# Turning weight pieces and x tiles by DMA transposes in the up pass of a fused feed-forward block

## The chip, the cores and the metric

The kernel runs on the 8 cores of one Trainium2 chip. Each core computes one of the 8 sequences of the batch (2048 tokens of 1024 numbers) and quantises all weights for itself; no core waits for another. The metric is the device time of the slowest core, in microseconds (us), as the median of several runs.

## The reference, cut to what matters

The layer is a macaron: half a feed-forward block, an attention block, half the same feed-forward block again. Every linear layer of the feed-forward block rounds both its operands to a 4-bit grid, in blocks of 16 along the contracted dimension.

```
def fp4_quant_dequant(x):          # blocks of 16 along the last dim
    scale = max(|block|) / 6;  q = GRID[searchsorted(MID, |x| / scale)] * sign(x) * scale
def ffn(x):
    gate = quant(x) @ quant(w_gate).T        # 2048x1024 @ 1024x2816
    up   = quant(x) @ quant(w_up).T
    h    = silu(gate) * up
    return quant(h) @ quant(w_down).T        # 2048x2816 @ 2816x1024
x = x + 0.5 * ffn(layernorm(x))
x = x + attention(layernorm(x))
x = x + 0.5 * ffn(layernorm(x))
```

Blocks lie along the contracted dimension, so a tile is quantised with its rows on the partitions and has to be turned (transposed in blocks of 128x128) before TensorE can contract it.

## The kernel before, in words

The first feed-forward block runs in an up pass (gate and up matrices, to about 485 us) and a down pass; attention and the second feed-forward block follow. The change is in the up pass alone.

**The work of the up pass.** Weights come in 68 pieces (`WPIECES`), 128 rows by 1024 or 768 columns, first the gate and up rows by chunk (six chunks of 512 or 256 output columns), then w_down. A piece is loaded in float32 (`wl`, five buffers), gets its block maxima and inverses on VectorE (`block_inverse`), is scaled on GpSimd, rounded by two ScalarE passes (`lower_round`) and put on the grid in bf16 by VectorE (`grid_w`, into `wq`, three buffers). An x tile (16 of them, 128 tokens) goes the same way: statistics, normalisation, scaling, rounding, and `grid_x` into `xq0`, of which there is **one** buffer. Then piece and tile are turned: TensorE transposes eight 128x128 blocks into a PSUM bank (`turn0`, L560) and ScalarE copies the bank to its place (`w_out`, L985, into the chunk's weights `Wc` or into `Wd0`; L1002 into `xqT0[t]`).

A unit is one x tile times one chunk: 8 matmuls for gate and 8 for up (L586), then SiLU on ScalarE, then the product `make_h` on VectorE (L1317) into one of four `hc` buffers, which SyncE's queue stores to DRAM (`s_h`). There are 96 units, in the order `GU`: the first 32 run chunks 0 and 1 over the tiles as these are made, the next 32 run chunks 2 and 3, the last 32 chunks 4 and 5.

**The order.** Every engine's program is written slot by slot. Unit n runs on TensorE in slot n+4, its `make_h` on VectorE in slot n+5. From tile 4 on, VectorE quantises tile t in slot 2t+2, just behind scaling tile t+1, and TensorE needs it in slot 2t+4. Engines run their programs in order, and wait on semaphores; SyncE's program issues all DMAs of this pass but four, on one hardware queue (q1). The four are issued by GpSimd at slots 10, 16, 22 and 28: DRAM-to-DRAM copies that cast an attention weight matrix (1024x1024) to bf16 (`s_a`, q0). They are called casts below.

In the second feed-forward block the same turning is already done by DMA transposes (L463 for x, L474 for h), from one SBUF tile to another.

Of the kernel before, what the change touches and what calls it, by code (L numbers as in the profile page):

```python
# [18 lines left out]
DK = DM // TILE  # L19
# [122 lines left out]
def build_program():  # L142
# [213 lines left out]

    def up_traffic(y):
# [17 lines left out]
        load_x(3)  # L375
        for s in range(SLOTS):
            if s == 70:
                for name, dst, src in (("p128t", p128t, dp128), ("mask4", mask4, dmask),
                                       ("cosr", cosr, dcos), ("sinr", sinr, dsin),
                                       ("gb", gb, dgb), ("bmask", bmask, dbmask)):  # L380
                    landed(y.dma_start(out=dst[:], in_=src), "ld_tables", name)
                S.same(("ld_tables", "bmask"), ("ld_tables",))
            t = XSTEP.get(s, -2)
            if t >= -1 and t + 5 < NT:
                y.wait_ge(*at("x_normed0", t + 1))
                load_x(t + 5)
# [22 lines left out]
            if FLUSH + 2 <= s < FLUSH + 5:  # L409
                if s == FLUSH + 2:  # L410
                    y.wait_ge(*at("w_quantised", NP - 1))
                    y.wait_ge(*at("turned0", TURN0[("w", NP - 1)]))
                load_h(y, s - FLUSH - 2)
# [150 lines left out]
    def up_tensor(t):  # L564
        for s in range(SLOTS):
            if XSTEP.get(s - 1, -1) >= 0:
                i = XSTEP[s - 1]
                t.wait_ge(*at("xq_made0", i))
                turn0(t, ("x", i), xq0, 0, 8)
            for i in grids_in(s - 1):  # L570
                t.wait_ge(*at("w_quantised", i))
                turn0(t, ("w", i), wq[i % 3], 0, WPIECES[i][3] // 128)
            n = s - LEAD
            if 0 <= n < NGU:
                i, c = GU[n]
                mw = CH[c][1]
                if i == 0:
                    for w in "gu":
                        t.wait_ge(*at("w_resident", last_piece(c, w)))
                if c == 0:  # L580
                    t.wait_ge(*at("turned_out0", TURN0[("x", i)]))
# [9 lines left out]
    def down_tensor(t):  # L591
# [24 lines left out]
    def turns0():  # L616

        out = []
        for s in range(SLOTS):
            if XSTEP.get(s - 1, -1) >= 0:  # L620
                out += [("x", XSTEP[s - 1])]
            out += [("w", i) for i in grids_in(s - 1)]
        return out + [("h", i, q) for i in range(NT) for q in range(3)]
# [345 lines left out]
    def up_scalar(s):  # L969
        def w_out(i):  # L970
            n, r, c, w = WPIECES[i]
            u = TURN0[("w", i)]
            if n == "d":
                dst = Wd0[:].rearrange("p (k q) -> p k q", q=DM)[
                    :, c // 128:(c + w) // 128, r * 128:(r + 1) * 128]
            else:
                ch = r // 4
                mw = CH[ch][1]
                dst = Wc[n][ch % 3][:, 0:DK * mw].rearrange("p (k q) -> p k q", q=mw)[
                    :, :, r % 4 * 128:(r % 4 + 1) * 128]  # L980
                if ch >= 3:
                    s.wait_ge(*at("gu0", NU[(NT - 1, ch - 3)]))
                    s.wait_ge(*at(f"st_c{n}{ch % 3}", ch - 3))
            s.wait_ge(*at("turned0", u))
            done(s.copy(dst, psT[u % 2][:, 0:w].rearrange("p (k q) -> p k q", q=128)),  # L985
                 "turned_out0", u)
            S.same(("turned_out0", u), ("w_resident", i))

        for k in range(SLOTS):
# [8 lines left out]
            if XSTEP.get(k - 1, -1) >= 0:  # L998
                i = XSTEP[k - 1]
                u = TURN0[("x", i)]  # L1000
                s.wait_ge(*at("turned0", u))
                done(s.copy(xqT0[i][:], psT[u % 2][:]), "turned_out0", u)  # L1002
# [12 lines left out]
            for i in grids_in(k - 1):  # L1015
                w_out(i)
# [371 lines left out]
    def statistics1(v, i):  # L1388
# [5 lines left out]
        done(v.bn_stats(z["st6"][:, 6:12], x[:, 512:1024]), "x_stats1", i)  # L1394
        v.wait_ge(*at("x_stats1", i))
# [75 lines left out]
    def attention_statistics(v, c):  # L1471
# [5 lines left out]
        done(v.bn_stats(a6[:, 6:12], x[:, 512:1024]), "a_stats", c)  # L1477
        v.wait_ge(*at("a_stats", c))
        done(v.bn_aggr(amv[:], a6[:]), "a_var", c)

    def attention_vector(v):
# [53 lines left out]
        def gate_o(c):  # L1535
# [9 lines left out]
            done(v.bn_stats(o6[:, 6:12], og[:, 512:1024]), "o_stats", c)  # L1545
            v.wait_ge(*at("o_stats", c))
# [93 lines left out]
    def inverse_root(g, mv, r, eps, tag, key):  # L1640

        done(g.tensor_scalar(r[:, 0:1], mv[:, 1:2], eps, None, ALU.add), tag + "_a", *key)  # L1642
        g.wait_ge(*at(tag + "_a", *key))
        done(g.tensor_tensor(r[:, 1:2], r[:, 0:1], mhalf[:], ALU.pow), tag + "_b", *key)
        done(g.tensor_scalar(r[:, 3:4], mv[:, 0:1], -1.0, None, ALU.mult), tag + "_c", *key)
        g.wait_ge(*at(tag + "_b", *key))
        g.wait_ge(*at(tag + "_c", *key))
# [117 lines left out]
```

## Time and profile before

| | |
|---|---|
| median of 3 runs (lowest, highest) | 1545.08 us (1540.67, 1552.39) |
| the profiled execution: its time / its span on the slowest core | 1543.0 us / 1541.5 us |
| busy over the span: TensorE, VectorE, ScalarE, GpSimd | 1335.9, 1118.4, 738.3, 347.6 us |
| of TensorE: turning weight pieces (L560, 528 transposes) | 45.7 us |
| DMA, mean | 217.89 MB, 141 GB/s |

The profile follows the slowest core. An engine's busy time says nothing of what a change in one stage is worth: the up pass alone has stretches that VectorE, the DMA queues and TensorE bound in turn, so the views are read by stretch of time. In rows of the timeline the first two numbers are start and duration in us, then engine, line and operation; a bracket at the end gives the idle time of that engine just before, and what ended it.

### The profile page before, as it was taken

Reading aid. Unit: us, or ns where it says so; the run is one execution under the profiler, and the core shown is the slowest. Engines: PE = TensorE matmul, PEld = TensorE weight load, DVE = VectorE, ACT = ScalarE, POOL = GpSimd, SP = SyncE. Lnnn points to the kernel's source line nnn. Section 1 sums busy time; section 2 is a strip of 40 time slices with the busy share of each in tenths; the row PEclk is TensorE's granted clock in tenths of the full one; section 3 lists DMA queues with packets and bytes.
Section 4 is the critical chain, followed back from the end, with each engine's and each line's share of the span. In section 5 each row is a group of like instructions: output and inputs, shape, how many; then the busy total and the mean of one; then the engine's idle time right before and its main releaser. Section 6 shows DMA issues by size and latency. Waiting matters only on the chain.

```text
span 1541.5 us, 25511 instructions; the slowest of 8 cores (1525.8 to 1541.5 us)
## 1 busy us (share of the span) xinstructions
PE 1335.9 (87%) x8328; PEld 723.4 (47%) x8328; DVE 1118.4 (73%) x1518; ACT 738.3 (48%) x934; POOL 347.6 (23%) x365
## 2 busy tenths in 40 slices
PE   0465889999896999897999999967999999999995
PEld 0232334555553544455665666633444444444442
DVE  7985886888756999925667776645778778778772
ACT  5684555888743655524555555533233232233320
POOL 5541222665522232301122221110000000000000
PEclk9978999999997999998999999989999999999998
DMA  6459897687852589714232231174331421322211
GB/s 198 144 172 198 174 166 226 181 255 248 260 187 84 200 270 314 263 69 144 93 121 105 112 127 56 56 250 156 89 74 54 98 62 53 98 62 61 77 49 46
DMA packets 115489, 217.89 MB, mean 141 GB/s; under 512 B 68064, under 2 KB 70368, under 8 KB 110368
## 3 DMA queue, kind: packets, MB, share of 16 engines
q1 hardware_dynamic: 114816, 207.62, 42.5%
q0 software_dynamic: 544, 8.65, 4.7%
q8 instruction: 69, 1.13, 0.3%
q14 instruction: 60, 0.49, 0.1%
HBM read 143.89 MB, written 73.92 MB: 141 GB/s over the span
## 4 chain that ended last, share of the span: by engine, by line
PE 59%; DVE 20%; DMA 8%; issue 7%; ACT 2%; DVEq 1%; SPq 1%; POOL 0%; ACTq 0%; POOLq 0%
PE psd L666 10%; PE psg L650 10%; PE psu L650 10%; PE psP L716 6%; DMA s_h<-hc 6%; PE psg L586 5%; PE psu L586 5%; PE psP L737 4%; PE psd L610 3%; DVE bmh L1252 3%; DVE hq L1270 2%; DVE wbm L1252 2%; PE psP L830 2%; PE psT L560 2%; DVE wq L1270 1%
## 5 line engine op out<-in xcount | busy, mean ns | idle before, releaser
L1609 POOL TENSOR_TENSOR wl<-wl,wiv 128x1024 f32<-128x1024 f32 (+1 forms) x68 | 175.3, 2577 | 145.5 <-DVE wiv L1258 145.5
L586 PE MATMUL psg<-Wcg,xqT 128*128 128x512 bf16 (+1 forms) x768 | 178.8, 378 | 6.5 <-DVE hc L1317 4.2
L650 PE MATMUL psg<-Wg,xqT 128*128 128x512 bf16 (+1 forms) x768 | 169.7, 364 | 7.0 <-DVE hB L1422 2.9
L586 PE MATMUL psu<-Wcu,xqT 128*128 128x512 bf16 (+1 forms) x768 | 172.6, 369 | 0.0
L650 PE MATMUL psu<-Wu,xqT 128*128 128x512 bf16 (+1 forms) x768 | 169.3, 364 | 0.0
L666 PE MATMUL psd<-Wd,hqT 128*128 128x512 bf16 x704 | 156.4, 382 | 11.3 <-DMA hqT<-hqB 11.3
L610 PE MATMUL psd<-Wd,hqT 128*128 128x512 bf16 x704 | 159.5, 383 | 0.0
L1085 ACT ACTIVATE sg<-psg 128x512 f32<-128x512 f32 x96 | 53.5, 559 | 197.4 <-PE psg L650 195.9
L560 PE MATMUL psT<-ident,wq 128*128 128x128 bf16 x528 | 45.7, 236 | 95.2 <-DVE wq L1270 68.8
L650 PEld LDWEIGHTS psg<-Wg,xqT 128*128 128x128 bf16 x768 | 75.3, 98 | 85.3 <-issue 9.3
L586 PEld LDWEIGHTS psu<-Wcu,xqT 128*128 128x128 bf16 x768 | 77.0, 100 | 81.6 <-issue 6.8
L666 PEld LDWEIGHTS psd<-Wd,hqT 128*128 128x128 bf16 x704 | 69.2, 98 | 95.8 <-issue 14.0
L650 PEld LDWEIGHTS psu<-Wu,xqT 128*128 128x128 bf16 x768 | 75.6, 98 | 78.7 <-issue 3.1
L586 PEld LDWEIGHTS psg<-Wcg,xqT 128*128 128x128 bf16 x768 | 74.8, 101 | 76.7 <-issue 18.5
L1642 POOL TENSOR_SCALAR rs<-mv 128x1 f32<-128x1 f32 x32 | 6.8, 214 | 459.2 <-DVE mv L1396 377.9
L610 PEld LDWEIGHTS psd<-Wd,hqT 128*128 128x128 bf16 x704 | 68.3, 99 | 78.0 <-issue 3.6
L1317 DVE TENSOR_TENSOR hc<-sg,psu 128x512 f32<-128x512 f32 x96 | 60.6, 636 | 60.6 <-ACT sg L996 21.8
L1516 DVE TENSOR_TENSOR sTm<-psC,mask 128x512 bf16<-128x512 f32 x64 | 41.2, 686 | 67.2 <-PE psC L779 66.9
L560 PEld LDWEIGHTS psT<-ident,wq 128*128 128x128 bf16 x528 | 37.3, 105 | 111.3 <-issue 102.4
L1609 POOL TENSOR_TENSOR hin<-hin,ivh0B 128x1280 f32<-128x1280 f32 x16 | 53.4, 3340 | 159.0 <-DVE ivh0B L1258 159.0
L1270 DVE SCALAR_TENSOR_TENSOR wq<-wl,wsh 128x1024 bf16<-128x1024 bf16 (+1 forms) x68 | 82.0, 1205 | 9.2 <-ACT wl L961 9.1
L1252 DVE TENSOR_REDUCE wbm<-wl 128x64 f32<-128x1024 f32 (+1 forms) x68 | 80.3, 1181 | 10.9 <-DMA wl<-wdown 6.9
(133 smaller groups left out, 2402.7 us busy)
## 6 DMA issues: line engine op xcount, KB each, us to landing
hin<-s_h SPq DMA_DIRECT2D x16, 1408.0 KB, 9.9
s_h<-hc SPq DMA_DIRECT2D x80, 256.0 KB, 5.5
xin<-x SPq DMA_DIRECT2D x32, 512.0 KB, 8.9
wl<-wgate SPq DMA_DIRECT2D x22, 512.0 KB, 4.4
wl<-wup SPq DMA_DIRECT2D x22, 512.0 KB, 4.5
wl<-wdown SPq DMA_DIRECT2D x16, 512.0 KB, 5.1
s_x<-xin SPq DMA_DIRECT2D x16, 512.0 KB, 7.6
xl<-s_x SPq DMA_DIRECT2D x16, 512.0 KB, 7.3
```

The costliest lines, as they stand in the source:

```text
L560: m = t.transpose(psT[u % 2][:, s * 128:(s + 1) * 128], src[:, (s0 + s) * 128:(s0 + s + 1) * 128], ident[:])
L586: m = t.matmul(ps[n % 3][:, 0:mw], xqT0[i][:, kk * 128:(kk + 1) * 128], Wc[w][c % 3][:, kk * mw:(kk + 1) * mw], start=(kk == 0), stop=(kk ...
L610: m = t.matmul(ps[:, hf * 512:(hf + 1) * 512], hqT0[i % 2][:, kk * 128:(kk + 1) * 128], Wd0[:, kk * DM + hf * 512:kk * DM + (hf + 1) * 512 ...
L650: m = t.matmul(ps[n % 2][:, 0:mw], xT[:, kk * 128:(kk + 1) * 128], z["W" + w][:, DK * m0 + kk * mw:DK * m0 + (kk + 1) * mw], start=(kk == ...
L666: m = t.matmul(psd1[:, hf * 512:(hf + 1) * 512], z["hqT"][:, kk * 128:(kk + 1) * 128], z["Wd"][:, kk * DM + hf * 512:kk * DM + (hf + 1) * ...
L716: m = t.matmul(ps[:, e * 256:(e + 1) * 256], aw[n][:, kk * DM + m_ * 128:kk * DM + (m_ + 1) * 128], xnT[g % 2][:, kk * GTOK:(kk + 1) * GTO ...
L737: m = t.matmul(ps[:], xnT[g % 2][:, kk * GTOK + j * 128:kk * GTOK + (j + 1) * 128], aw["v"][:, kk * DM + hf * 512:kk * DM + (hf + 1) * 512 ...
L1085: done(s.activation(z["sg"][n % 2][:, 0:mw], psg1[n % 2][:, 0:mw], AF.Silu), f"silu{f}", n)
L1252: done(v.tensor_reduce(bm[:, 0:nb], wb(src), AX.X, ALU.max, apply_absolute_value=True), tag + "_max", *key)
L1270: done(v.scalar_tensor_tensor(wb(dst), low[:, :, :, 0], P_64, over16(sh, nb), ALU.mult, ALU.mult), tag + "_quantised", *key)
L1317: done(v.tensor_tensor(hc[n % 4][:, 0:mw], sg0[n % 2][:, 0:mw], psu0[n % 3][:, 0:mw], ALU.mult), "h_made0", n)
L1609: done(g.tensor_tensor(wb(x), wb(x), over16(iv, nb), ALU.mult), scaled or name + "_scaled", *key)
```

## The change: what it does, and the diff

All 84 turns of the up pass (68 pieces, 16 x tiles) leave TensorE and ScalarE. SyncE issues a DMA transpose for each instead (`turn_w`, `turn_x`), at the head of the slot after the one in which VectorE made the tile. Who waited for the turn or the copy now waits for the landing of that DMA: TensorE for its weights and x tiles, SyncE for the store of a chunk's weights, and VectorE before it writes `wq` (three pieces later) or `xq0` (the next tile) again. The down pass turns its h tiles on TensorE as before. The rest of the diff gives some semaphores on VectorE and GpSimd common names.

```
+    def w_landed(e, c, n):
+        last = last_piece(c, n)
+        for i in range(last - CH[c][1] // TILE + 1, last + 1):
+            e.wait_ge(*at(f"w_turned{i % 8}", i))
...
+        def turn_w(i):
...
+            y.wait_ge(*at("w_quantised", i))
+            landed(y.dma_start_transpose(out=out, in_=wq[i % 3][:, 0:w]), f"w_turned{i % 8}", i)
+
+        def turn_x(t):
+            y.wait_ge(*at("xq_made0", t))
+            landed(y.dma_start_transpose(out=by_block(xqT0[t][:]), in_=xq0[:]),
+                   f"x0_turned_{t % 4}", t)
+
         for s in range(SLOTS):
+            if XSTEP.get(s - 1, -1) >= 0:
+                turn_x(XSTEP[s - 1])
+            for i in grids_in(s - 1):
+                turn_w(i)
...
     def up_tensor(t):
         for s in range(SLOTS):
-            if XSTEP.get(s - 1, -1) >= 0:
-                i = XSTEP[s - 1]
-                t.wait_ge(*at("xq_made0", i))
-                turn0(t, ("x", i), xq0, 0, 8)
-            for i in grids_in(s - 1):
-                t.wait_ge(*at("w_quantised", i))
-                turn0(t, ("w", i), wq[i % 3], 0, WPIECES[i][3] // 128)
...
                 if c == 0:
-                    t.wait_ge(*at("turned_out0", TURN0[("x", i)]))
+                    t.wait_ge(*at(f"x0_turned_{i % 4}", i))
...
     def up_scalar(s):
-        def w_out(i):
...
-                done(s.copy(xqT0[i][:], psT[u % 2][:]), "turned_out0", u)
...
         def grid_x(i):
             v.wait_ge(*at("x0_rounded", i))
             if i >= 1:
-                v.wait_ge(*at("turned0", TURN0[("x", i - 1)]))
+                v.wait_ge(*at(f"x0_turned_{(i - 1) % 4}", i - 1))
...
         def grid_w(i):
             v.wait_ge(*at("w_rounded", i))
             if i >= 3:
-                v.wait_ge(*at("turned0", TURN0[("w", i - 3)]))
+                v.wait_ge(*at(f"w_turned{(i - 3) % 8}", i - 3))
```

SyncE's program around slots 14 to 18, before (`xin` are loads of x tiles, 512 KB each, `s_h` stores of `hc`, `wl` loads of pieces):

```order
L359 DMA xin_3<-x 128x1024 [waits x_normed0]
L403 DMA s_h<-hc 128x512 [waits h_made0] x2
L359 DMA xin_0<-x 128x1024 [waits x_normed0]
L403 DMA s_h<-hc 128x512 [waits h_made0]
L363 DMA wl<-wgate 128x1024 [waits w_quantised]
L403 DMA s_h<-hc 128x512 [waits h_made0]
L359 DMA xin_1<-x 128x1024 [waits x_normed0]
```

and after:

```order
L364 DMA xin_3<-x 128x1024 [waits x_normed0]
L433 DMA s_h<-hc 128x512 [waits h_made0]
L399 DMA_TRANSPOSE xqT_6<-xq 128x8x128 [waits x0_quantised]
L433 DMA s_h<-hc 128x512 [waits h_made0]
L364 DMA xin_0<-x 128x1024 [waits x_normed0]
L433 DMA s_h<-hc 128x512 [waits h_made0]
L399 DMA_TRANSPOSE xqT_7<-xq 128x8x128 [waits x0_quantised]
L368 DMA wl<-wgate 128x1024 [waits w_quantised]
L433 DMA s_h<-hc 128x512 [waits h_made0]
L395 DMA_TRANSPOSE Wcg<-wq 128x8x128 [waits w_quantised]
L364 DMA xin_1<-x 128x1024 [waits x_normed0]
```

The turns of x tiles 6 and 7 now stand in this queue, that of tile 7 behind an x load and a store.

VectorE's program in slot 18, before: tile 9 is scaled (`bmx0` to `xn0_1`), then tile 8 is put on the grid (`xq0`), then a `make_h`:

```order
L1252 TENSOR_REDUCE bmx0<-xn0_1 128x64 [waits x_normed0,x0_scaled]
L1255 TENSOR_SCALAR shx0_1<-bmx0 128x64 [waits x0_max]
L1258 RECIPROCAL ivx0<-shx0_1 128x64 [waits x0_sh]
L1264 SCALAR_TENSOR_TENSOR xn0_1<-xn0_1,ivx0 128x1024 [waits x0_inv]
L1270 SCALAR_TENSOR_TENSOR xq0<-xn0_0,shx0_0 128x1024 [waits x0_rounded,turned0]
L1317 TENSOR_TENSOR hc1<-sg0_1,psu0_1 128x512 [waits silu0,gu0,st_h1]
```

and after:

```order
L1245 TENSOR_REDUCE bmx0<-xn0_1 128x64 [waits x_normed0,x0_scaled]
L1248 TENSOR_SCALAR shx0_1<-bmx0 128x64 [waits block_max]
L1251 RECIPROCAL ivx0<-shx0_1 128x64 [waits block_sh]
L1257 SCALAR_TENSOR_TENSOR xn0_1<-xn0_1,ivx0 128x1024 [waits x0_inv]
L1263 SCALAR_TENSOR_TENSOR xq0<-xn0_0,shx0_0 128x1024 [waits x0_rounded,x0_turned_3]
L1310 TENSOR_TENSOR hc1<-sg0_1,psu0_1 128x512 [waits silu0,gu0,st_h1]
```

Nothing moved on this engine, but the wait of tile 8's grid was for TensorE's turn of tile 7 (`turned0`) and is now for the landing of tile 7's DMA (`x0_turned_3`).

## Rows read from the trace of the kernel before

**Rows 1.** Busy us of each engine by stretch, TensorE's clock, DMA share, GB/s.

```profile
0.00:117.00 117.00, 44.98 (x264) 24.81 (x265) 93.96 (x130) 77.89 (x77) 61.32 (x54) 0.93 0.55 175
117.00:247.00 130.00, 97.62 (x533) 46.01 (x532) 94.18 (x132) 66.32 (x75) 28.54 (x47) 0.93 0.92 177
247.00:372.00 125.00, 125.00 (x743) 63.27 (x742) 106.91 (x146) 100.94 (x116) 72.79 (x29) 1.00 0.74 233
```

**Rows 2.** Timeline of TensorE in chunk 2: one unit, a turn, the next unit.

```profile
296.22 1.89 PE L586 MATMUL psg<-Wcg,xqT 128*128 128x512 bf16 x8
...
299.67 0.61 PE L560 MATMUL psT<-ident,wq 128*128 128x128 bf16 x8
300.12 1.89 PE L586 MATMUL psg<-Wcg,xqT 128*128 128x512 bf16 x8
```

**Rows 3.** Timeline of VectorE: the block maxima of two pieces that follow each other.

```profile
297.56 1.21 DVE L1252 TENSOR_REDUCE wbm<-wl 128x64 f32<-128x1024 f32 x1
...
301.31 1.22 DVE L1252 TENSOR_REDUCE wbm<-wl 128x64 f32<-128x1024 f32 x1
```

**Rows 4.** Timeline of VectorE: its longest wait for ScalarE in the first 117 us.

```profile
82.59 1.23 DVE L1270 SCALAR_TENSOR_TENSOR wq<-wl,wsh 128x1024 bf16<-128x1024 bf16 x1 [3.43 <-ACT wl L961]
```

**Rows 5.** DMA transposes of x tiles, second block: us to landing; queue q1, window 1138:1140.

```profile
xqT<-xq SPq DMA_TRANSPOSE x15, 2.8
...
q1 hardware_dynamic: 668, 0.17, 37.3%
```

**Rows 6.** Timeline of GpSimd: the issues of the four casts.

```profile
117.20 0.64 POOL L1619 DMA_DIRECT2D s_aq<-wq  x1
...
157.79 0.62 POOL L1619 DMA_DIRECT2D s_ak<-wk  x1 [0.22 <-issue]
...
191.38 0.62 POOL L1619 DMA_DIRECT2D s_av<-wv  x1
...
221.05 0.62 POOL L1619 DMA_DIRECT2D s_ao<-wo  x1 [0.21 <-issue]
```

**Rows 7.** DMA issues: the casts, KB each and us from issue to landing.

```profile
s_aq<-wq POOLq DMA_DIRECT2D x1, 2048.0 KB, 27.7
s_ak<-wk POOLq DMA_DIRECT2D x1, 2048.0 KB, 23.8
s_av<-wv POOLq DMA_DIRECT2D x1, 2048.0 KB, 24.7
s_ao<-wo POOLq DMA_DIRECT2D x1, 2048.0 KB, 21.2
```

**Rows 8.** DMA queues (packets, MB, share): two lines 159:180, then 182:185.

```profile
q0 software_dynamic: 65, 2.10, 91.7%
q1 hardware_dynamic: 36, 0.15, 3.2%
...
q1 hardware_dynamic: 451, 1.16, 102.2%
```

**Rows 9.** Timeline of VectorE: tiles 5, 7, 8 and 11 are put on the grid.

```profile
129.76 1.22 DVE L1270 SCALAR_TENSOR_TENSOR xq<-xn,shx 128x1024 bf16<-128x1024 bf16 x1
...
162.63 1.22 DVE L1270 SCALAR_TENSOR_TENSOR xq<-xn,shx 128x1024 bf16<-128x1024 bf16 x1
...
173.09 1.22 DVE L1270 SCALAR_TENSOR_TENSOR xq<-xn,shx 128x1024 bf16<-128x1024 bf16 x1
...
202.52 1.22 DVE L1270 SCALAR_TENSOR_TENSOR xq<-xn,shx 128x1024 bf16<-128x1024 bf16 x1
```

**Rows 10.** Timeline of VectorE: its waits for a stored `hc` in casts 1 and 3.

```profile
143.11 0.69 DVE L1317 TENSOR_TENSOR hc<-sg,psu 128x512 f32<-128x512 f32 x1 [12.13 <-DMA s_h<-hc]
...
216.83 0.69 DVE L1317 TENSOR_TENSOR hc<-sg,psu 128x512 f32<-128x512 f32 x1 [2.61 <-DMA s_h<-hc]
```

**Rows 11.** Timeline of TensorE: matmuls after the first cast; the first of chunk 2.

```profile
149.58 3.62 PE L586 MATMUL psg<-Wcg,xqT 128*128 128x512 bf16 x8
...
247.31 1.89 PE L586 MATMUL psg<-Wcg,xqT 128*128 128x512 bf16 x8
```

More of the change, by code:

```diff
@@ L375, in up_traffic @@
         load_x(3)
+        def turn_w(i):
+            n, r, c, w = WPIECES[i]
+            if n == "d":
+                out = Wd0[:].rearrange("p (k q) -> p k q", q=DM)[
+                    :, c // 128:(c + w) // 128, r * 128:(r + 1) * 128]
+            else:
+                ch = r // 4
+                mw = CH[ch][1]
+                out = Wc[n][ch % 3][:, 0:DK * mw].rearrange("p (k q) -> p k q", q=mw)[
+                    :, :, r % 4 * 128:(r % 4 + 1) * 128]
+                if ch >= 3:
+                    y.wait_ge(*at("gu0", NU[(NT - 1, ch - 3)]))
+                    y.wait_ge(*at(f"st_c{n}{ch % 3}", ch - 3))
+            y.wait_ge(*at("w_quantised", i))
[4 more added lines that the diff above has]
+                   f"x0_turned_{t % 4}", t)
         for s in range(SLOTS):
+            if XSTEP.get(s - 1, -1) >= 0:
+                turn_x(XSTEP[s - 1])
+            for i in grids_in(s - 1):
+                turn_w(i)
             if s == 70:
@@ L410, in up_traffic @@
                 if s == FLUSH + 2:
-                    y.wait_ge(*at("w_quantised", NP - 1))
-                    y.wait_ge(*at("turned0", TURN0[("w", NP - 1)]))
+                    for i in range(NP - 8, NP):
+                        y.wait_ge(*at(f"w_turned{i % 8}", i))
                 load_h(y, s - FLUSH - 2)
@@ L600, in down_tensor @@
             if i == 0:
-                t.wait_ge(*at("w_resident", NP - 1))
+                for j in range(NP - 8, NP):
+                    t.wait_ge(*at(f"w_turned{j % 8}", j))
                 t.wait_ge(*at("h_made0", NGU - 1))
@@ L616, in turns0 @@
     def turns0():
[L618 to L623, printed above, removed]
+        return [("h", i, q) for i in range(NT) for q in range(3)]
     def x_turn1(t, i):
@@ L969, in up_scalar @@
     def up_scalar(s):
-        def w_out(i):
[L971 to L987, printed above, removed]
         for k in range(SLOTS):
@@ L997, in up_scalar @@
                      "silu0", n)
[L998 to L1001, printed above, removed]
-                done(s.copy(xqT0[i][:], psT[u % 2][:]), "turned_out0", u)
             if k in XROUND:
@@ L1252, in block_inverse @@
         done(v.tensor_reduce(bm[:, 0:nb], wb(src), AX.X, ALU.max, apply_absolute_value=True),
-             tag + "_max", *key)
-        v.wait_ge(*at(tag + "_max", *key))
+             "block_max", tag, *key)
+        v.wait_ge(*at("block_max", tag, *key))
         done(v.tensor_scalar(sh[:, 0:nb], bm[:, 0:nb], HSC, HMIN, ALU.mult, ALU.max),
-             tag + "_sh", *key)
-        v.wait_ge(*at(tag + "_sh", *key))
+             "block_sh", tag, *key)
+        v.wait_ge(*at("block_sh", tag, *key))
         done(v.reciprocal(iv[:, 0:nb], sh[:, 0:nb]), tag + "_inv", *key)
@@ L1286, in statistics @@
             v.bn_stats(st6[:, 0:6], xin0[i % 4][:, 0:512])
-            done(v.bn_stats(st6[:, 6:12], xin0[i % 4][:, 512:1024]), "x_stats0", i)
-            v.wait_ge(*at("x_stats0", i))
+            done(v.bn_stats(st6[:, 6:12], xin0[i % 4][:, 512:1024]), "stats", "x0", i)
+            v.wait_ge(*at("stats", "x0", i))
             done(v.bn_aggr(mv0[:], st6[:]), "x_var0", i)
@@ L1393, in statistics1 @@
         v.bn_stats(z["st6"][:, 0:6], x[:, 0:512])
-        done(v.bn_stats(z["st6"][:, 6:12], x[:, 512:1024]), "x_stats1", i)
-        v.wait_ge(*at("x_stats1", i))
+        done(v.bn_stats(z["st6"][:, 6:12], x[:, 512:1024]), "stats", "x1", i)
+        v.wait_ge(*at("stats", "x1", i))
         done(v.bn_aggr(z["mv"][:], z["st6"][:]), "x_var1", i)
@@ L1476, in attention_statistics @@
         v.bn_stats(a6[:, 0:6], x[:, 0:512])
-        done(v.bn_stats(a6[:, 6:12], x[:, 512:1024]), "a_stats", c)
-        v.wait_ge(*at("a_stats", c))
+        done(v.bn_stats(a6[:, 6:12], x[:, 512:1024]), "stats", "a", c)
+        v.wait_ge(*at("stats", "a", c))
         done(v.bn_aggr(amv[:], a6[:]), "a_var", c)
@@ L1544, in gate_o @@
             v.bn_stats(o6[:, 0:6], og[:, 0:512])
-            done(v.bn_stats(o6[:, 6:12], og[:, 512:1024]), "o_stats", c)
-            v.wait_ge(*at("o_stats", c))
+            done(v.bn_stats(o6[:, 6:12], og[:, 512:1024]), "stats", "o", c)
+            v.wait_ge(*at("stats", "o", c))
             done(v.bn_aggr(omv[:], o6[:]), "o_var", c)
@@ L1640, in inverse_root @@
     def inverse_root(g, mv, r, eps, tag, key):
[L1642 to L1647, printed above, removed]
+        done(g.tensor_scalar(r[:, 0:1], mv[:, 1:2], eps, None, ALU.add), "var_eps", tag, *key)
+        g.wait_ge(*at("var_eps", tag, *key))
+        done(g.tensor_tensor(r[:, 1:2], r[:, 0:1], mhalf[:], ALU.pow), "inv_std", tag, *key)
+        done(g.tensor_scalar(r[:, 3:4], mv[:, 0:1], -1.0, None, ALU.mult), "neg_mean", tag, *key)
+        g.wait_ge(*at("inv_std", tag, *key))
+        g.wait_ge(*at("neg_mean", tag, *key))
         done(g.tensor_tensor(r[:, 2:3], r[:, 3:4], r[:, 1:2], ALU.mult), tag, *key)
```

6 lines of the change are left out of this document (2 added, 4 removed).

## The prediction, as it was made

> **What bounds the kernel now.** I first cut the up pass into stretches by busy time [rows 1]. Only 247 to 372 us (chunks 2 and 3) is bound by TensorE: it is busy for all 125 us. Up to 117 us VectorE is (94 of 117 us), quantising pieces. From 117 to 247 us nobody is busy throughout, and the DMA share is the highest of all, 0.92, at only 177 GB/s. A queue that is full and moves little is waiting for something, so I read that stretch queue by queue.
>
> In it lie the four casts [rows 6], each of which takes 21 to 28 us to land [rows 7]. Between 159 and 180 us, inside the second cast, the cast's queue moves 65 packets, and the hardware queue, which carries every other DMA of the pass, moves 36 packets, 0.15 MB, in 21 us. As soon as the cast is done the same queue moves 451 packets, 1.16 MB, in 3 us [rows 8]. So **during a cast the hardware queue stands still**. Loads prefetched by several tiles and four `hc` buffers hide this today: VectorE waits 12.1 us for a stored `hc` in the first cast and 2.6 us in the third [rows 10]. The second cast's wait is short and left out; the fourth's is contained in the start of chunk 2, which is compared as a whole below.
>
> **The change, part by part.** The sum is made against the profiled execution's own 1543.0 us (1.5 us more than its span; 2.1 us below the median, 1545.08).
>
> *x tiles in a cast.* A turn lands 2.8 us after its issue where the queue is empty [rows 5], more than a turn and a copy on the engines; but that has nearly a slot of cover, and VectorE, not TensorE, sets the pace there. What counts is a turn issued inside a cast. A cast is issued from GpSimd's program at slots 10, 16, 22 and 28. SyncE issues tile t's turn after slot 2t+2, so the turns of tiles 4, 7, 10 and 13 come inside a cast (tile 7's grid starts 4.8 us after the second cast's issue [rows 6, 9], and its turn goes out after grid and `make_h`, some 7 us after), and in the queue behind an x load of 512 KB and a store of 256 KB. The 0.15 MB that gets through does not even empty what stands ahead. I therefore take it that these four turns land only when the cast is over. The queue then moves 0.39 MB per us [rows 8], so the 0.77 MB ahead takes 2.0 us; the turn itself needs about 1.2 us of the queue (0.17 MB in 37.3% of 2 us is 0.23 MB per us, 0.26 MB to move) [rows 5]. As the queue wakes about 1.6 us before the cast's own landing (180 against 157.79 + 23.8 = 181.6 us), the turn lands about 2 us after the cast.
>
> TensorE stops at the unit of that tile. VectorE stops at the grid of the next tile, since `xq0` is still being read, and everything in its program behind that stands too. SyncE can only issue what they release. Per cast:
>
> - Cast 1: turn lands at 117.2 + 27.7 + 2 = 146.9. VectorE reaches tile 5's grid at 129.8 [rows 9] and idles 17.1 us. That takes the place of the 12.1 us wait for `hc`: **+5.0**.
> - Cast 2: 157.8 + 23.8 + 2 = 183.6, against tile 8's grid at 173.1 [rows 9]: 10.5. In the next slot `make_h` waits for the unit that TensorE only now starts, and starts at its lower clock: after the pause behind cast 1 eight matmuls took 3.62 us where they take 1.89 at the full clock [rows 2, 11], that is 1.2 instead of 2.4 GHz. I take 2 us for this: **+12.5**.
> - Cast 3: 191.4 + 24.7 + 2 = 218.1, against tile 11's grid at 202.5: 15.6, in place of the 2.6 us wait [rows 10]: **+13.0**. A piece on VectorE hides the cold start here.
> - Cast 4: 221.05 + 21.2 + 2 = 244.3. Behind it come the six units of tiles 13 to 15, 3.45 us each without turns (3.90 less 0.45 [rows 2]) and 1.9 us for the cold start: 22.6 us, so chunk 2 begins at 266.9 instead of 247.3 [rows 11]: **+19.6**.
>
> Together +50.1 us. From 247 us on TensorE bounds, so nothing gives this back.
>
> The Trainium skill (DMA: Bandwidth & Descriptors, section Queues, rings and completion order) says that a DMA engine goes round its queues packet by packet, and drains a whole packet, typically 9 to 17 descriptors and at most 64, before it changes. The trace shows about one record of the hardware queue for each engine in a round of the cast (36 records against 65 in 21 us); were 64 small records of a turn drained at once, a turn would get through inside a cast, which is a rival below.
>
> *Chunks 2 and 3.* 29 pieces were turned here, at 0.45 us of TensorE each [rows 2]: 13.1 us go, all on the bound. Late next is VectorE: a slot with a piece takes it 3.75 us [rows 3], so 29 such slots make 109 us, and TensorE alone needs 32 x 3.45 = 110. But the DMA queue is next to it: 0.74 of 125 us is 92 us [rows 1], and 29 turns at 1.2 us add 35, 127 in all for a stretch that would be 112 long. How much of this overlaps no row shows: if it adds up, the stretch is 2 us longer than now; if it overlaps, 13 shorter; with loads arriving late on top, 8 longer. I take **-5**, the middle.
>
> The Trainium skill (Advanced Engine Details and Errata, section X-Bar Transpose (TRN2)) expects 350 to 400 GB/s of DMA transposes, as fast as plain DMAs. By the trace one tile takes 1.2 us, 0.23 MB per us. By the page's figure the 29 turns would take an estimated 20 us instead of 35, the queue 112, and this term would be about -11 and the time 6 us lower.
>
> *The start.* ScalarE's copies delayed its rounding, for which VectorE once waited 3.4 us [rows 4]: **-3.4**. Against that `grid_w` now waits for the landing of the piece three before. In slot 2 three turns are issued together, behind the load that waits for the third quantised piece; VectorE has about 2 us of work before it needs the first of them. At 2.8 us to landing when idle [rows 5], and with a 512 KB load ahead, I take **+3** (1 to 6).
>
> *Chunks 4 and 5.* 16 pieces more leave TensorE (-7 at most), and 16 turns join a queue that delays loads already (+6 at most): **0**. 84 DMA issues on SyncE are hidden, since SyncE mostly waits for VectorE; the place where that cover is gone is the casts, counted above. The other ScalarE copies were off the path.
>
> Sum: 50.1 - 5 - 3.4 + 3 + 0 = 44.7. Forecast: 1543.0 + 44.7 = **1588 us**.
>
> **The rivals.**
>
> *Faster: the turns are early enough.* If the turns of a cast land before the queue freezes, or pass it, the x waits vanish and only the gains are left: 13 us in chunks 2 and 3, 3.4 at the start, some 4 us of shorter waits: 1543 - 20 = 1523. For it: 2.8 us to landing, and the share of 0.92 shows that some of the stretch is still used for moving. Against it: at a cast's start the turn stands at the end of a queue with 0.77 MB in it. It decides if a turn lands within about 8 us, the time until VectorE needs `xq0`. 7%.
>
> *Some casts spare their tile*, because a turn's 256-byte records pass in groups, or because one slips in ahead: half the loss, 1543 + 25 - 5 = 1563. For it: nothing in the trace shows a transpose beside a cast. Against it: 0.77 MB of plain transfers ahead. 12%.
>
> *The gains and losses nearly cancel*, with a delay of 15 us or less, around 1550. 6%.
>
> *Earlier tiles are caught too.* The turn of tile 6 (or 12) is issued some 3 us before cast 2 (or 4). If it misses the start, VectorE stops one tile earlier and about 10 us of its work, now beside the cast, falls behind it: 1598 for one, 1608 for both. For it: the queue is nearly full then. Against it: 2.8 us would just do. 25%.
>
> *The change doesn't do what it says*: pieces land in strided places (256 bytes in every 1 or 2 KB), and no row shows such a transpose. If it took twice as long, the queue would bound chunks 2 and 3: 92 + 70 = 162 us, +37, 1630. 5%; the forecast itself keeps 45%.
>
> **How the numbers follow.** The range takes in the forecast with its bounds (-8 and +13 in chunks 2 and 3, a few us at the start), the spared and the earlier tiles: 1560 to 1614; cancelling, faster and strided cases, 18%, stay out. What a measurement of this kernel can tell from no change is about 1%, 15 us. Slower by more: forecast, earlier tiles, spared casts and strides, 87%; within: 6%; faster: 7%.
>
> **What the profile after would show.** Right: four pauses of VectorE between 125 and 270 us, 10 to 18 us each, ended by a DMA on `xqT`, just after a cast's landing, at the grid of tiles 5, 8, 11 and 14; x turns there with 15 us or more to landing; chunk 2's first unit near 267 us and its 32 units in 112 to 125 us. Wrong: x turns that land in 3 to 6 us everywhere, or a chunk 2 and 3 stretch longer than 130 us with the DMA share at 1.

## The result, and the profile after

The changed kernel takes 1591.5 us (median of 4 runs, 1591.4 to 1592.8), the kernel before 1548.7 in the same comparison: a ratio of 1.028, 95% interval [1.023, 1.033]. The profiled execution took 1591.37 us, its span is 1589.8 us, 48.3 more than that of before. Medians here and below take in some disturbed executions, which the ratios leave out; experiments are therefore compared by ratio.

The page of the changed kernel: the span, TensorE's busy time, the DMA traffic and the chain of work by line.

```profile
span 1589.8 us, 24108 instructions; the slowest of 8 cores (1577.2 to 1589.8 us)
...
PE 1295.2 (81%) x7672; PEld 681.7 (43%) x7672; DVE 1117.6 (70%) x1518; ACT 664.0 (42%) x850; POOL 346.3 (22%) x365
...
DMA packets 202140, 239.32 MB, mean 151 GB/s; under 512 B 154720, under 2 KB 157024, under 8 KB 197024
...
PE psd L685 10%; PE psg L669 9%; PE psu L669 9%; PE psP L735 6%; DMA xqT<-xq 5%; PE psd L634 4%; PE psP L756 4%; SPq L395 3%; DVE wbm L1245 3%; DVE bmh L1245 2%; PE psg L609 2%; DVE hq L1263 2%; PE psu L609 2%; PE psP L849 2%; DVE wq L1263 1%
```

TensorE and ScalarE lost the work that the diff takes from them (TensorE was 1335.9 us busy, ScalarE 738.3), and it bought nothing. New in the chain are the landing of x turns (5%) and SyncE's issue of piece turns (L395, 3%).

The casts, by GpSimd's timeline, and their time to landing (compare [rows 6, 7]):

```profile
126.02 0.64 POOL L1612 DMA_DIRECT2D s_aq<-wq  x1
...
173.45 0.62 POOL L1612 DMA_DIRECT2D s_ak<-wk  x1 [0.22 <-issue]
...
215.62 0.62 POOL L1612 DMA_DIRECT2D s_av<-wv  x1
...
265.55 0.62 POOL L1612 DMA_DIRECT2D s_ao<-wo  x1 [0.21 <-issue]
```

```profile
s_aq<-wq POOLq DMA_DIRECT2D x1, 2048.0 KB, 26.2
...
s_ak<-wk POOLq DMA_DIRECT2D x1, 2048.0 KB, 21.9
...
s_av<-wv POOLq DMA_DIRECT2D x1, 2048.0 KB, 31.1
s_ao<-wo POOLq DMA_DIRECT2D x1, 2048.0 KB, 16.3
```

VectorE's timeline at the grids of tiles 2, 5, 8, 11 and 14. The bracket is its idle time just before.

```profile
83.88 1.23 DVE L1263 SCALAR_TENSOR_TENSOR xq<-xn,shx 128x1024 bf16<-128x1024 bf16 x1 [5.22 <-DMA xqT<-xq]
...
157.63 1.23 DVE L1263 SCALAR_TENSOR_TENSOR xq<-xn,shx 128x1024 bf16<-128x1024 bf16 x1 [17.59 <-DMA xqT<-xq]
...
196.84 1.23 DVE L1263 SCALAR_TENSOR_TENSOR xq<-xn,shx 128x1024 bf16<-128x1024 bf16 x1 [10.81 <-DMA xqT<-xq]
...
249.72 1.22 DVE L1263 SCALAR_TENSOR_TENSOR xq<-xn,shx 128x1024 bf16<-128x1024 bf16 x1 [24.45 <-DMA xqT<-xq]
...
283.55 1.23 DVE L1263 SCALAR_TENSOR_TENSOR xq<-xn,shx 128x1024 bf16<-128x1024 bf16 x1 [6.99 <-DMA xqT<-xq]
```

Four long pauses, one for each cast. Each ends 1.5 to 5.4 us after its cast has landed (issue and time to landing of the first, 126.02 + 26.2 = 152.2, against 157.6; 195.4 against 196.8; 246.7 against 249.7; 281.9 against 283.6). SyncE's timeline shows where the late turns stood (start, duration of the issue itself):

```profile
129.57 18.32 SPq L395 DMA_TRANSPOSE Wcg<-wq  x1
...
177.78 12.96 SPq L399 DMA_TRANSPOSE xqT<-xq  x1
...
220.15 24.64 SPq L399 DMA_TRANSPOSE xqT<-xq  x1
...
269.88 8.32 SPq L399 DMA_TRANSPOSE xqT<-xq  x1
```

`SPq` is SyncE's queue. Between the casts the issue of an x turn mostly takes 1.3 to 1.5 us. In the first cast a piece's turn holds SyncE for 18 us, and tile 4's turn, behind it in the program, is issued only at 152.45; in the other three the x turn's own issue is held. It looks as if the queue took no more; e11 below tests whether the delay needs this.

The stages are cut at the units that begin them. TensorE's timeline, three lines of before and three of after: the first unit of chunk 2, the first of chunk 4, the first matmul of the down pass.

```profile
254.21 1.89 PE L586 MATMUL psg<-Wcg,xqT 128*128 128x512 bf16 x8
...
377.34 1.89 PE L586 MATMUL psg<-Wcg,xqT 128*128 128x512 bf16 x8
...
496.54 5.93 PE L610 MATMUL psd<-Wd,hqT 128*128 128x512 bf16 x22
```

```profile
306.28 1.89 PE L609 MATMUL psg<-Wcg,xqT 128*128 128x512 bf16 x8
...
422.92 1.89 PE L609 MATMUL psg<-Wcg,xqT 128*128 128x512 bf16 x8
...
547.68 6.22 PE L634 MATMUL psd<-Wd,hqT 128*128 128x512 bf16 x22
```

Stage by stage, after less before, in us. The times in brackets and the column "measured" are those of the slowest core of each execution (core 1 before, core 0 after); the last column has the median of the eight cores after, less that of before.

| stage | predicted | measured | eight cores |
|---|---|---|---|
| start to the issue of cast 1 (117.20, now 126.02) | -0.4 | +8.8 | +10.2 |
| issue of cast 1 to that of cast 2 (40.59, now 47.43) | +5.0 | +6.8 | +8.3 |
| cast 2 to cast 3 (33.59, now 42.17) | +12.5 | +8.6 | +10.3 |
| cast 3 to cast 4 (29.67, now 49.93) | +13.0 | +20.3 | +13.0 |
| cast 4 to the first unit of chunk 2 (33.16, now 40.73) | +19.6 | +7.6 | +10.9 |
| chunks 2 and 3 (123.13, now 116.64) | -5 | -6.5 | -9.3 |
| chunks 4 and 5 (119.20, now 124.76) | 0 | +5.6 | +7.0 |
| the rest (1044.96, now 1042.12) | 0 | -2.8 | -2.1 |
| sum | +44.7 | +48.3 | +48.3 |

### The profile page after: what moved, and what is told of

It is laid out like the page before. It is cut to its first block, busy times and chain, and to the rows that moved or that the text cites. A ratio compares the mean times of both kernels' runs of the same rounds, so it can differ in the third digit from the quotient of the medians.

```text
span 1589.8 us, 24108 instructions; the slowest of 8 cores (1577.2 to 1589.8 us)
## 1 busy us (share of the span) xinstructions
PE 1295.2 (81%) x7672; PEld 681.7 (43%) x7672; DVE 1117.6 (70%) x1518; ACT 664.0 (42%) x850; POOL 346.3 (22%) x365
## 4 chain that ended last, share of the span: by engine, by line
PE 51%; DVE 21%; DMA 10%; issue 9%; SPq 5%; ACT 2%; DVEq 1%; POOL 1%; ACTq 0%; POOLq 0%
PE psd L685 10%; PE psg L669 9%; PE psu L669 9%; PE psP L735 6%; DMA xqT<-xq 5%; PE psd L634 4%; PE psP L756 4%; SPq L395 3%; DVE wbm L1245 3%; DVE bmh L1245 2%; PE psg L609 2%; DVE hq L1263 2%; PE psu L609 2%; PE psP L849 2%; DVE wq L1263 1%
## 5 line engine op out<-in xcount | busy, mean ns | idle before, releaser
L609 PE MATMUL psg<-Wcg,xqT 128*128 128x512 bf16 (+1 forms) x768 | 184.2, 387 | 205.1 <-DMA xqT<-xq 106.8
L1078 ACT ACTIVATE sg<-psg 128x512 f32<-128x512 f32 x96 | 53.5, 559 | 197.8 <-PE psg L669 196.9
L996 ACT ACTIVATE sg<-psg 128x512 f32<-128x512 f32 x96 | 52.4, 552 | 157.9 <-PE psg L609 153.8
L978 ACT ACTIVATE wl<-wl 128x1024 f32<-128x1024 f32 (+1 forms) x68 | 70.0, 1030 | 87.4 <-POOL wl L1602 87.4
L1245 DVE TENSOR_REDUCE wbm<-wl 128x64 f32<-128x1024 f32 (+1 forms) x68 | 80.3, 1181 | 10.8 <-DMA wl<-wdown 7.3
```

What stands on the lines that cost most here:

```text
L609: m = t.matmul(ps[n % 3][:, 0:mw], xqT0[i][:, kk * 128:(kk + 1) * 128], Wc[w][c % 3][:, kk * mw:(kk + 1) * mw], start=(kk == 0), stop=(kk ...
L978: done(s.activation(x, x, AF.Identity, scale=P_M64), name + "_lowered", *key)
L1078: done(s.activation(z["sg"][n % 2][:, 0:mw], psg1[n % 2][:, 0:mw], AF.Silu), f"silu{f}", n)
```

## The experiments

The theory behind the prediction: a cast stops the hardware queue, and x turns caught in it stop VectorE and TensorE. The rivals: the turns are slow in themselves or their bytes fill the queue; the pieces' turns cost it, not those of x; the order in SyncE's one queue does it, not the casts.

### x tiles alone, pieces alone

Turns of x by DMA and of pieces by TensorE, then the other way round:

```
 e1, on the kernel before:  + turn_x(XSTEP[s - 1]) in up_traffic;  - turn0(t, ("x", i), xq0, 0, 8)
 e2, on the changed kernel: - turn_x(XSTEP[s - 1]);  + turn0(t, ("x", i), xq0, 0, 8) and its copy
```

> Only the 16 x tiles are turned by DMA; the weight pieces stay on TensorE and ScalarE. Theory A (x turns are caught behind the four casts): nearly the whole loss stays, 1580 to 1600 us, with four pauses of VectorE ended by a DMA on xqT. Rival B (the 68 piece turns fill the hardware queue and delay everything): most of the loss goes, 1545 to 1560 us.

> Only the 68 weight pieces are turned by DMA; the x tiles stay on TensorE and ScalarE. Theory A: the loss is gone, and what is left is the gain in chunks 2 and 3 less some delay at the start and in the piece loads, 1530 to 1548 us. Rival B: most of the loss stays, 1570 us or more.

x alone: ratio 1.029 [1.024, 1.034], the whole loss, with pauses of 16.7, 10.6, 13.4 and 7.4 us and one of 7.2 at tile 2; cast 1 is issued at 127.68. VectorE's first long pause there:

```profile
157.19 1.23 DVE L1266 SCALAR_TENSOR_TENSOR xq<-xn,shx 128x1024 bf16<-128x1024 bf16 x1 [16.74 <-DMA xqT<-xq]
```

Pieces alone: 1.003 [1.000, 1.007]; cast 1 at 115.19. So the loss is that of the x turns, at the start too (+10.5 against -2.0). But pieces alone gain nothing either: the unit of tile 0 and chunk 5 begins at 376.32 (380.79 before), the down pass at 502.28 (496.54 before). On the slowest cores a lead of 4.5 us became a lag of 5.7 in chunks 4 and 5; by the medians of the eight cores a lead of 8.0 us at chunk 4 shrank to 1.3 at the down pass.

### The casts taken out of the up pass

```
-            if s in (10, 16, 22, 28):
-                n = "qkvo"[(s - 10) // 6]
-                landed(g.dma_start(out=s_a[n], in_=dw[n]), "st_a", n)
...                                   # in down_pool, ahead of scale_h0(g, k)
+            if k in (1, 4, 7, 10):
+                n = "qkvo"[(1, 4, 7, 10).index(k)]
+                landed(g.dma_start(out=s_a[n], in_=dw[n]), "st_a" + n, n)
```

> The changed kernel with the four casts moved from the up pass to the down pass (steps 1, 4, 7 and 10 of its loop, the attention weights loaded as each lands). Theory A: the four pauses of VectorE for xqT (17.6, 10.8, 24.5 and 7.0 us) vanish, about -55 us, to 1530 to 1545 us, plus what the casts cost in the down pass. Rival B (a fuller queue, not the casts): the x turns still land late, and the time stays above 1570 us.

> The kernel before, with the same move of the casts: the control for the third run. Theory A: the waits for a stored hc (12.1, 1.0, 2.6, 4.6 us) vanish, about -15 us, to 1525 to 1535 us, plus the same cost in the down pass, so the two kernels then differ by 15 us or less. Rival B: the difference between the two kernels stays near 40 us.

TensorE's timeline, first matmul of the down pass, in the changed kernel and in the kernel before with late casts:

```profile
489.35 6.27 PE L634 MATMUL psd<-Wd,hqT 128*128 128x512 bf16 x22
```

```profile
489.85 7.09 PE L610 MATMUL psd<-Wd,hqT 128*128 128x512 bf16 x22
```

The up pass of the changed kernel ends 58.3 us earlier than at 547.68, that of before 6.7 earlier than at 496.54, and they end together. By the medians of the eight cores the down pass begins at 485.1 and 486.8 us with late casts, and at 542.2 and 492.6 with the casts in the up pass. After 120 us the longest wait on `xqT` is 2.97 us on VectorE and 4.7 on TensorE. All of the 51 us that the up pass had lost hangs on the casts, and without them the turns' own time and bytes cost nothing on balance. Together with e1 and e2 these runs show the cause: the casts and the x turns, neither without the other.

Neither kernel became fast, as the down pass now costs both over 40 us more: ratios 1.023 [1.018, 1.029] and 1.026 [1.020, 1.032]. There a cast stops the loads of h, as the waits of the control between 500 and 900 us say (total, times, longest):

```profile
DVE bmh L1252 <- DMA hin<-s_h: 46.3, 6, 20.5
```

A cast delays whatever transfer someone waits for; the up pass of before hid most of it because its loads ran ahead and its turns used no queue.

### Shorter records in the casts

Each cast as two DMAs of 512 columns, so that its records carry 1 KB instead of 32 KB of the result:

```
+                for c in range(0, DM, 512):
+                    landed(g.dma_start(out=s_a[n][:, c:c + 512], in_=dw[n][:, c:c + 512]), "st_a", n)
```

> The changed kernel with each cast issued as two DMAs, of 512 columns each, so that the same bytes go in records of one row's half instead of long ones. Theory A with its reason (the hardware queue gets one record for each long record of a cast, and so stands still): x turns then land inside the casts, the four pauses shrink to a few us each, 1535 to 1555 us. Rival C (a cast stops the hardware queue whatever its records, by its bytes or by GpSimd's issue): no change or a longer standstill, 1580 us or more.

> The kernel before with the casts issued in the same halves: the control. Theory A: the waits for a stored hc (20 us in all) vanish, 1525 to 1538 us. Rival C: 1545 us or more.

Missed: the changed kernel gets worse, 1.039 [1.037, 1.041], with pauses of 22.6, 16.1, 17.6 and 15.0 us. The kernel before stays where it was, 1.000 [0.997, 1.002], though its casts now take 41 to 54 us. The queues of the changed kernel inside the first cast (142 to 143 us: packets, MB, share):

```profile
q0 software_dynamic: 108, 0.11, 72.9%
q1 hardware_dynamic: 108, 0.03, 28.5%
```

108 against 108: the two queues take turns record by record, whatever a record holds. The same queues from 145 to 150 us, and the time to landing of tile 4's turn, under way then:

```profile
q0 software_dynamic: 274, 0.27, 97.3%
q1 hardware_dynamic: 278, 0.07, 49.1%
...
xqT<-xq SPq DMA_TRANSPOSE x1, 22.9
```

274 records of 1 KB fill 97.3% of 16 engines for 5 us, so an engine is busy some 0.28 us with each. A turn has about 1050 records, 66 for each engine; one after each of 66 records of the cast makes an estimated 19 us, and the turn took 22.9. The theory had the ratio right, but not what a record of 1 KB costs, and there are now more than enough of them to last for a whole turn.

### A second buffer, and later stores

```
 e7: + xq0 = [A(f"xq0_{i}", DM, BF16) for i in range(2)]      # grid t waits for the turn of t - 2
 e8: + for c in [c for c in range(6) if n == max(NU[(0, c)], 4)]:   # chunk 0's stores of 1 MB, 4 slots later
```

> The changed kernel with two xq0 buffers, so that VectorE need not wait for a tile's turn before it writes the next. If the single buffer is what makes a late turn dear, most of the loss goes (1555 us or less). If TensorE's own wait for the tile is, VectorE only runs on to the make_h of that tile's unit, one slot later, and gains 2 to 6 us in each cast: 1570 to 1587 us. I expect the second.

> The changed kernel with the two stores of chunk 0's weights (1 MB each) issued four slots later, beside chunk 1's. For the start, 8.8 us later at the first cast's issue than before: if the turn of x tile 1 is late because it stands behind these two stores in the queue, VectorE's wait of 5.2 us for it goes and the first cast is issued 4 to 7 us earlier; if the turns themselves fill the queue, the wait stays. Of the whole time 0 to 6 us are gained, since the four pauses follow the casts.

With two buffers the ratio is 1.028 [1.026, 1.030]. Cast 1 is issued at 120.65, 5.4 us earlier, as tile 2's grid no longer waits; behind it nothing was gained. VectorE no longer waits at the grid but at the next product, which needs the unit of the same late tile:

```profile
158.03 0.69 DVE L1310 TENSOR_TENSOR hc<-sg,psu 128x512 f32<-128x512 f32 x1 [16.91 <-PE psu L609]
...
198.64 0.69 DVE L1310 TENSOR_TENSOR hc<-sg,psu 128x512 f32<-128x512 f32 x1 [15.08 <-PE psu L609]
```

The single `xq0` was not what cost in the casts; TensorE's own wait for the tile is enough. With the stores later the wait of 5.2 us at tile 2's grid is gone and cast 1 is issued at 122.74, 3.3 us earlier, but the pauses behind the casts are 23.3, 12.0, 17.1 and 11.2 us, and the ratio is 1.033 [1.032, 1.035]. Missed: what was gained ahead of the casts was lost behind them.

### Casts cut into four

```
+            if s in range(10, 42, 2):
+                n, r = "qkvo"[(s - 10) // 8], (s - 10) // 2 % 4 * 256
+                landed(g.dma_start(out=s_a[n][r:r + 256, :], in_=dw[n][r:r + 256, :]), "st_a", n)
```

> Each of the four casts of the changed kernel (1024 rows, issued at GpSimd's slots 10, 16, 22, 28) is issued as four casts of 256 rows, one in every second slot from 10 to 40; bytes and record size are unchanged, so each piece should stop the other queue's records for about a quarter of a whole cast, some 5 us, and then let the turns through. In the changed kernel a turn that lands about 26 us after its cast's issue shows as a pause of 17.6 us, so some 8 us of lateness are hidden. Theory (it is the length of one unbroken stop that costs, not the cast's bytes): no pause on xqT of over 5 us after 120 us, 1540 to 1560 us (32 to 52 under the changed kernel's 1591.5). Rival (the bytes of the casts or the many small records of the turns cost the time, however it is cut): the waits on xqT add up to the same 60 us in smaller pieces, 1580 to 1595 us. Between them: what is hidden per tile is less than a piece's stop, 1560 to 1580.

> The same division of the casts in the kernel before, where only the h stores and the loads of x and of weight pieces are on the queue that stops. Theory: the waits of 12.1 and 2.6 us for an h buffer go, 1528 to 1540 us against the 1542 to 1545 of the kernel before in these comparisons. Rival (as with the casts in 512 columns, the casts only take longer to land and the waits move): 1538 to 1548. If this run and the divided casts of the changed kernel come within 10 us of each other, the casts' unbroken stop was nearly all of what the change costs.

Missed, and the rival was right: 1.037 [1.035, 1.038]. The waits of the changed kernel from 110 to 300 us, and the first two of the six pauses:

```profile
PE psg L609 <- DMA xqT<-xq: 64.0, 7, 11.0
...
DVE xq L1263 <- DMA xqT<-xq: 51.7, 6, 9.4
```

```profile
146.58 1.23 DVE L1263 SCALAR_TENSOR_TENSOR xq<-xn,shx 128x1024 bf16<-128x1024 bf16 x1 [8.31 <-DMA xqT<-xq]
...
173.94 1.23 DVE L1263 SCALAR_TENSOR_TENSOR xq<-xn,shx 128x1024 bf16<-128x1024 bf16 x1 [9.42 <-DMA xqT<-xq]
```

A quarter takes some 10 us to land, not 5, and VectorE has about 6 us of work between the end of a caught tile's grid and the next grid: six pauses of 8 to 9.4 us for four of 7 to 24. In the kernel before the waits for `hc` go, but a wait of 15.3 us for a weight piece comes in their place. The profiled execution took 1545.9 us, against a median of 1541.0 without the division; its others spread up to 1559.8, so the ratio (1.012 [1.010, 1.014]) is no measure of what that wait costs. Cut into four, the casts are not hidden; smaller parts were not tried.

### A queue of its own for the x turns

ScalarE issues the x turns (on the kernel of e1, so that no turn is on SyncE's queue):

```
-            y.wait_ge(*at("xq_made0", t))
-            landed(y.dma_start_transpose(out=by_block(xqT0[t][:]), in_=xq0[:]),
...
+                s.wait_ge(*at("xq_made0", i))
+                landed(s.dma_start_transpose(out=by_block(xqT0[i][:]), in_=xq0[:]),
```

> The kernel with the x tiles alone turned by DMA (pieces on TensorE), whose four long pauses were 16.7, 10.6, 13.4 and 7.4 us (and 7.2 at tile 2, behind the two 1 MB stores) at 1590 us; here ScalarE issues the x turns, so that they have a queue of their own and nothing but turns stands in it. In that kernel the issue of a caught turn took 9.8 to 16.8 us on SyncE, which speaks for the order in SyncE's queue as the cause. Theory 1 (the DMA engines take records of the queues in turn, so a turn of 1048 records waits behind a cast's long records whichever hardware queue it is in; rows 8 have 65 records of the cast against 36 of the other queue in 21 us): the four pauses stay, 7 to 18 us each, only the one at tile 2 goes, 1580 to 1590 us. Theory 2 (the turn waits for its place behind the loads and stores of SyncE's queue): pauses of at most 3 us, 1540 to 1552 us. Between: a queue of its own takes a third record for two, pauses halve, 1560 to 1575.

Ratio 1.037 [1.035, 1.039]: dearer than either theory said, but in the first one's way. Tile 4's turn is issued in 1.23 us and nothing stands ahead of it; ScalarE's timeline, and the time to landing of that one issue:

```profile
125.97 1.23 ACTq L995 DMA_TRANSPOSE xqT<-xq  x1
```

```profile
xqT<-xq ACTq DMA_TRANSPOSE x1, 28.9
```

The queues inside the cast, 138 to 143 us, and after it, 148 to 153 us (q10 is the turns' queue):

```profile
q0 software_dynamic: 16, 0.52, 96.2%
q1 hardware_dynamic: 16, 0.06, 4.7%
q10 hardware_dynamic: 16, 0.00, 0.4%
...
q1 hardware_dynamic: 571, 1.51, 81.0%
q10 hardware_dynamic: 810, 0.20, 17.9%
```

There are 16 DMA engines. In 5 us inside the cast each serves one record of every queue: 32 KB for the cast, 256 bytes for the turn, which needs about 1050 of them. From 128 to 143 us the turn got 48 records; behind the cast, from 148 to 153 us, 810. So neither the order in SyncE's queue nor its held issue is needed for the delay: records taken in turn are enough. The pauses are 21.7, 15.1, 13.7 and 12.3 us. At the start the order does matter: with their own queue the turns cost tile 2's grid 1.9 us instead of 7.2, and cast 1 is issued at 121.06.

### Only the pieces of chunks 2 and 3

The kernel before, with pieces 25 to 53 turned by DMA:

```
+    BY_DMA = range(25, 54)
...
+            for i in grids_in(s - 1):
+                if i in BY_DMA:
+                    turn_w(i)
```

> The kernel before with only the weight pieces 25 to 53 turned by DMA (those whose turn falls into chunks 2 and 3, where TensorE is busy all the time); x tiles and all other pieces are turned by TensorE with ScalarE copies. No cast is under way then, and the crowded queue of chunks 4 and 5 has no turns added. Theory (the change's only gain is TensorE's time in chunks 2 and 3, 123.1 against 116.6 us, and it is lost in chunks 4 and 5 by the crowded queue, 119.2 against 124.8): the gain stays, 1534 to 1541 us, ratio 0.995 to 0.999, and the kernel beats both. Rival (chunks 4 and 5 wait for the last pieces of the down projection, whose loads set the end whatever comes earlier): the gain is given back there, ratio 0.999 to 1.004.

1537.5 us against 1541.4, ratio 0.9974 [0.9965, 0.9984]: a quarter of a per cent below the kernel before, little, but clear of the interval. TensorE's timeline: the first units of chunk 2 and of chunk 4, and the down pass:

```profile
252.86 1.89 PE L618 MATMUL psg<-Wcg,xqT 128*128 128x512 bf16 x8
...
366.58 1.89 PE L618 MATMUL psg<-Wcg,xqT 128*128 128x512 bf16 x8 [1.15 <-DVE hc L1353]
...
493.36 6.77 PE L642 MATMUL psd<-Wd,hqT 128*128 128x512 bf16 x22
```

Chunks 2 and 3 take 113.7 us (123.1 before, -9.4). But chunks 4 and 5 take 126.8 (119.2, +7.6), with all their turns on TensorE. The time came out as the theory said, the way was for the larger part the rival's: most of the lead is given back. Two waits of VectorE for loads of w_down lie in it; its timeline:

```profile
386.00 0.95 DVE L1285 TENSOR_REDUCE wbm<-wl 128x48 f32<-128x768 f32 x1 [4.03 <-DMA wl<-wdown]
...
395.78 1.22 DVE L1285 TENSOR_REDUCE wbm<-wl 128x64 f32<-128x1024 f32 x1 [2.93 <-DMA wl<-wdown]
```

But these loads are only a small part of the loss: the kernel before waits for the same two, 2.4 and 3.5 us. TensorE is 10.8 us ahead at the first unit of chunk 4, VectorE, whose grids it then waits for, only 7.3 (378.32 against 385.59 at the piece ahead of the first wait), and after the second wait 4.5 (395.78 against 400.30); a wait of 2.9 us for a turn lies between. Why VectorE gets no further ahead was not tested, nor whether moving the chunk stores and table loads of that stretch would keep the lead.

## Why the prediction was right, and where it was wrong

**The cause held.** Four pauses at the named grids, each ended by a turn just behind its cast, and the runs with late casts show that the up pass loses nothing without them. The four cast terms were to sum to 50.1 us and measure 43.3 (6.8 + 8.6 + 20.3 + 7.6), 42.5 by the medians of the eight cores. The rival by which earlier tiles are caught did not come about: the turns of tiles 6 and 12 were issued about 3 us ahead of casts 2 and 4, in 1.3 us, and no pause stands at tile 7 or 13. The pieces' strided places, the rival that would have made chunks 2 and 3 last 162 us, cost no such time (116.6). Not every sign came as told: two of the four pauses lie outside 10 to 18 us (24.5 and 7.0), and two of the four turns took less than 15 us to landing: tile 13's 13.6 and tile 4's 5.1, as it was issued only when cast 1 was over. The sign "chunk 2's first unit near 267 us" left out that the first three casts move the fourth; with the forecast's own terms it would have been near 297 (266.9 - 0.4 + 5.0 + 12.5 + 13.0).

**The start failed as a step.** It was priced by the pieces' wait and ScalarE's copies alone, -0.4. The pieces did about that (-2.0 in e2). The turns of tiles 1 to 3 were put down as having "nearly a slot of cover"; in the start they cost 10.5 us (e1). A turn was priced at 2.8 us, from an empty queue [rows 5], where the queue of that stretch holds two chunk stores of 1 MB just ahead of tile 1's turn. They are the 5.2 us wait at 83.88, which goes when they are issued later (e8); where the other 5 us of the turns' cost lie was not followed up.

**Cast 4 failed by a misread row.** The unit at 247.31 [rows 11] is tile 15 with chunk 0. Chunk 2 begins at 254.21, 32 units ahead of the one at 377.34. Chunk 2's start at 266.9, as worked out, was therefore 12.7 us late and not 19.6. The working itself held: 16.3 us to landing, 2 more to the turn, 22.6 for six units from a cold start gives 265.55 + 40.9 = 306.5, and 306.28 was measured. The rest of the miss is the cast, 16.3 instead of 21.2 us. With the row read rightly the four terms sum to 43.2, near the 43.3 and 42.5 measured.

**The casts' own lengths** were taken over from before. Cast 3 took 31.1 us instead of 24.7, and its term +20.3 instead of +13.0. That is this one core: on the seven others cast 3 took 17.8 to 23.0 us, and by the medians its term is +13.0, as forecast. Core 5, for one:

```profile
s_av<-wv POOLq DMA_DIRECT2D x1, 2048.0 KB, 22.2
```

Why it was long on core 0 is not settled. Cast 2 took 21.9 instead of 23.8 us; of its term's miss (8.6 instead of 12.5) some 1.5 us more are the cold start, priced at 2: from tile 8's grid to cast 3 it took 18.8 us, 18.3 before.

**What stands ahead of a turn** was told wrongly in part. It was to lie in the queue behind 0.77 MB. In fact SyncE was held at the issue. The time of landing comes out alike, and e11 shows that inside a cast the delay does not need the queue's order.

**Chunks 2 and 3** gave -6.5 for -5, and -9.3 by the medians. Their DMA share is 1.10 at 290 GB/s: some 128 us of packets in 116.6 us, close to the 127 worked out. Yet TensorE is busy for 111.3 us of them, so queue and TensorE overlap almost wholly, and the share is no bound by itself. The windows of the changed kernel, 117 to 247 us and chunks 2 and 3 (columns as in [rows 1]):

```profile
117.00:247.00 130.00, 63.55 (x265) 26.87 (x262) 66.84 (x96) 37.98 (x43) 22.49 (x39) 0.75 0.96 168
...
306.28:422.92 116.64, 111.31 (x514) 49.70 (x513) 102.66 (x144) 73.92 (x85) 71.15 (x28) 1.00 1.10 290
```

**Chunks 4 and 5** were set at 0 with -7 to +6 and gave +5.6, by the medians +7.0, just outside. What chunks 2 and 3 gain is mostly given back here, whoever turns the pieces of this stretch: -9.3 and +7.0 here, -10.2 and +7.4 in e2, -9.8 and +7.5 in e12 (medians of the eight cores).

So 1588 came near 1591.5 partly by luck, as misses of both signs met: the cast terms 6.8 too high, the start 9.2 and chunks 4 and 5 5.6 too low, chunks 2 and 3 and the rest 4.3 too high.

**The rule on packets.** The queue records of e11 (16, 16 and 16 in 5 us on 16 engines) and of e5 (108 and 108) show one record for a queue in a round. The Trainium skill (DMA: Bandwidth & Descriptors, section Queues, rings and completion order) has an engine drain a whole packet, typically 9 to 17 descriptors, before it changes queues. By that rule a turn's 66 records on each engine would need 4 to 8 rounds, about as many as a cast has (65 records on 16 engines in [rows 8]), and the turn would be largely through when the cast ends; measured were 3 of 66 (48 records on 16 engines). The measurement decides, and the rival that rested on groups of records falls.

## What to carry to other kernels

Before a step that someone waits for is moved from an engine to a DMA, list which long-record DMAs are under way when it is issued, on any queue: its time to landing then is theirs, and neither a queue of its own, nor a second buffer, nor cutting the long transfer brought it back here. Move only what is turned far ahead of its use and where the engine it frees is the bound (here the pieces of chunks 2 and 3, -9.4 us in the stretch), and look at the next stretch for what will be late there. Take the start of a stage from a count of its units, not from the window's edge.

## What the runs showed of the hardware that was not expected

- DMA engines served three queues one record each: in 5 us 16 records of 32 KB, 16 of the stores and loads and 16 of 256 bytes; 108 against 108 in 1 us with records of 1 KB.
- The issue of a DMA transpose on SyncE, otherwise about 1.3 us, was held for 8.3 to 24.6 us inside a cast; on a queue with nothing else in it, it took 1.23 us in the same place, and landed 28.9 us later.
- A cast of a quarter of the rows took about 10 us to land (four of them 40), a whole one 16 to 31 in the changed kernel.
